# Attention in a graph kernel: ScalarE squares and sums z and the centred h in sixteen small operations a chunk, and VectorE sums none of them

## The chip, the cores and the metric

The kernel runs on one core of one Trainium2 chip. The metric is the device time of one execution in microseconds (us); less is better.

## The reference

Four layers pass messages over a graph of 100,000 nodes of 64 features and 25,000 edges; after each layer x becomes `_layernorm(x + layer(x))`. The change touches the second layer, attention, and the normalisations behind it:

```python
q = (feats @ Wq + bq).reshape(n, H, D)          # 4 heads of 16
k = (feats @ Wk + bk).reshape(n, H, D)
v = (feats @ Wv + bv).reshape(n, H, D)
score = jnp.exp(jnp.clip(jnp.sum(k[src] * q[dst], axis=-1) / SCALE, -5.0, 5.0))
wv = segment_sum(v[src] * score[..., None], dst)
z = segment_sum(score, dst)
o = (wv / (z[..., None] + 1.0)).reshape(n, OH) @ Wo + bo
h = feats @ Wf + bf + o
ln = (h - mean(h)) * rsqrt(var(h) + eps) * gamma + beta
return h + ln
```

The layer's result is added to x and normalised once more. Both normalisations need, for each row of 64 values, the sum of the squares of a centred row: of h for the first, of z (the centred sum x + h + ln) for the second.

## The kernel before, in words

The program has the stages `front` (the sort of the edges and the first layer), `attention`, `spread` and `tail`, one after the other. Each engine has its own instruction list, written by hand, and the engines meet at semaphores only.

`attention` goes over the edges in 49 chunks of 512 (`CT` = 4 groups of 128 partitions). A chunk gives 8 blocks of 64 columns on 128 partitions: 4 blocks for the rows at the edges' sources and 4 for the other ends. TensorE leaves three products for each block in the four PSUM banks `pO`, which `prods` views: columns 0 to 63 are the centred h, the next 64 are gamma's part, the last 64 the remaining part of z. There is one set of these banks, so the products of chunk n may be written only once `centre_z` of chunk n-1 has read the previous ones (`products_src` waits for `zc_r`).

All engines step through an index n; in step n

- TensorE does score(n+1) (L1438), back(n) (L1413, L1414), turn(n+3) (L1405), queries(n+2) (L1428), products_src(n) (L1444), turn_w(n) (L1433), keys_and_values(n+2) (L1422), products_own(n) (L1450, L1453);
- ScalarE does square_h(n-1) (L1480), the square root of both variances (L357), exponent(n+1) (L1509), copy_src(n+3) (L1486), square_z(n-1) (L1503), bias_q(n+2) (L1492), copy_w(n) (L1498), which hands products_own its input;
- VectorE does sum_h_squares(n-1) (L1629), variance (L353), clip(n+1) (L1612), inverse (L362 to L365), centre_z(n-1) (L1636, L1638), normalise(n) (L1592 to L1597), weigh and sum_runs of n+1 (L1616, L1624), sum_z_squares(n-1) (L1633), multiply(n+2) (L1606), spread_own(n+3) (L1584), finish(n-2) (L1647, L1648).

The 16 sums of squares of a chunk stand in `st[:, 0, :]`: columns 0 to 7 for h of chunk n-1, columns 8 to 15 for z of chunk n-2. One `variance` and one `root` serve both. The square root and the exponential are in different activation tables, so ScalarE loads a table twice in each step (once ahead of L357, once ahead of L1509). GpSimd gathers and scatters rows by indirect DMA (L1362, L1370); SyncE loads and stores the rest.

Of the kernel before, what the change touches and what calls it, by code (L numbers as in the profile page):

```python
# [8 lines left out]
ALU = mybir.AluOpType  # L9
ACT = mybir.ActivationFunctionType  # L10
AX = mybir.AxisListType
# [3 lines left out]
H = 64  # L15
# [16 lines left out]
CT = 4  # L32
# [1221 lines left out]
def attention(nc, g):  # L1254
# [6 lines left out]
    with ExitStack() as ctx:  # L1261
# [13 lines left out]
        hsq = sb("h_squares", [P, 2 * CT, H])  # L1275
        zsq = sb("z_squares", [P, 2 * CT, H])
        u = sb("u", [P, 2 * CT, H])
        zc = sb("z_centred", [P, 2, 2 * CT, H])
        st = sb("stats", [P, 5, 4 * CT])
# [13 lines left out]
        prods = pO[:, :, 0:2 * 3 * H].rearrange("p b (t w) -> p b t w", t=2)  # L1293
        by_bank = lambda ap: ap.rearrange("p (b t) h -> p b t h", b=4)
# [12 lines left out]
        back_r, wvn_r, wt_r, wc_r, src_r, ownp_r, hsq_r, u_r, zc_r, zsq_r, rows_r = (sem(n) for n in (  # L1307
            "run_turned_back", "w_rows_ready", "w_turned", "w_copied", "src_products", "own_products", "h_squared",
            "u_ready", "z_ready", "z_squared", "x2_rows_ready"))
        s_set, s_flt, s_half, s_half_copied, s_down, s_z, s_step = (sem(n) for n in (  # L1310
            "constants_ready", "floats_ready", "half_flipped", "half_copied", "flipped", "z_step", "out_step"))
        root = InverseRoot(st, sem("variance_ready"), sem("root_ready"), sem("stat_step"))
        block = ctx.enter_context(nc.Block())
        chunk = lambda i: 0 <= i < CHUNKS
# [4 lines left out]
        @block.sync  # L1319
        def _(sp):  # L1320
            def load_keep(i):
                if i >= KB:
                    sp.wait_ge(run_r, i - KB + 1)
                at = SLOTS - ROWS + i * CW
                sp.dma_start(keep[:, i % KB, :], g["keep_down"][0, at:at + CW].partition_broadcast(P)).then_inc(keep_in[i % KB], 16)

            def load_own(i):
                if i >= GB:
                    sp.wait_ge(back_r, i - GB + 1)
                slots = g["x1_slots"][asc(i) * CW:(asc(i) + 1) * CW, :].rearrange("(p t) w -> p t w", t=CT)  # L1330
                for t in range(CT):
                    sp.dma_start(cs[:, i % GB, CT - 1 - t, W:W + H], slots[:, t, XC]).then_inc(own_in[i % GB], 16)

            def store(i):
                sp.wait_ge(rows_r, i + 1)
                sp.dma_start(g["X2S"][i * CW:(i + 1) * CW, :].rearrange("(p t) h -> p (t h)", t=CT),
                             xr[:, i % OB, 0:CT, :].rearrange("p t h -> p (t h)")).then_inc(xo_out[i % OB], 16)
                sp.dma_start(g["X2BS"][i * CW:(i + 1) * CW, :].rearrange("(p t) h -> p (t h)", t=CT),
                             xr[:, i % OB, CT:2 * CT, :].rearrange("p t h -> p (t h)")).then_inc(xb_out[i % OB], 16)

            for i in range(4):
                load_own(i)
                load_keep(i)
            for n in range(-1, CHUNKS + 3):
                if chunk(n + 5):
                    load_own(n + 5)
                    load_keep(n + 5)
                if chunk(n - 3):
                    store(n - 3)
            for b in range(OB):  # L1350
                sp.wait_ge(xo_out[b], 16 * len(range(b, CHUNKS, OB)))
                sp.wait_ge(xb_out[b], 16 * len(range(b, CHUNKS, OB)))
# [121 lines left out]
        @block.scalar  # L1474
        def _(act):
            def square_h(i):
                act.wait_ge(src_r, i + 1)
                act.wait_ge(ownp_r, i + 1)
                act.wait_ge(root.variance_ready, i)
                act.activation(by_bank(hsq[:, :, :]), prods[:, :, :, 0:H], ACT.Square).then_inc(hsq_r, 1)  # L1480

            def copy_src(i):
                act.wait_ge(turned, i + 1)
                if i >= TB:
                    act.wait_ge(src_r, i - TB + 1)
                act.activation(xs[0:H, i % TB, :], pT[0:H, :], ACT.Copy).then_inc(xs_r, 1)  # L1486

            def bias_q(i):
                act.wait_ge(q_r, i + 1)
                if i >= 1:  # L1490
                    act.wait_ge(prod_r, i)
                act.activation(qb[H:P, :], pQS[H:P, :], ACT.Identity, bias=g["b_q"][H:P, 0:1]).then_inc(qb_r, 1)  # L1492

            def copy_w(i):
                act.wait_ge(wt_r, i + 1)
                if i >= TB:
                    act.wait_ge(ownp_r, i - TB + 1)
                act.activation(cat[0:H, i % TB, :], pB[0:H, :], ACT.Copy).then_inc(wc_r, 1)  # L1498

            def square_z(i):  # L1500
                act.wait_ge(zc_r, i + 1)
                act.wait_ge(root.variance_ready, i + 1)
                act.activation(zsq[:, :, :], zc[:, i % 2, :, :], ACT.Square).then_inc(zsq_r, 1)  # L1503

            def exponent(i):
                act.wait_ge(clip_r, i + 1)
                if i >= 1:
                    act.wait_ge(run_r, i)
                act.activation(vw[:, :], clipped[:, :], ACT.Exp).then_inc(exp_r, 1)  # L1509

            for n in range(FIRST, LAST):
                if chunk(n - 1):
                    square_h(n - 1)
                if 0 <= n - 1 <= CHUNKS:
                    root.root(act, n)
                if chunk(n + 1):
                    exponent(n + 1)
                if chunk(n + 3):
                    copy_src(n + 3)
                if chunk(n - 1):  # L1520
                    square_z(n - 1)
                if chunk(n + 2):
                    bias_q(n + 2)
                if chunk(n):
                    copy_w(n)

        @block.vector
        def _(dve):
# [79 lines left out]
            def clip(i):  # L1608
                dve.wait_ge(score_r, i + 1)
                if i >= 1:  # L1610
                    dve.wait_ge(exp_r, i)
                dve.tensor_scalar(clipped[:, :], pQS[0:WZ, :], -5.0, 5.0, ALU.max, ALU.min).then_inc(clip_r, 1)  # L1612

            def weigh(i):
                dve.wait_ge(exp_r, i + 1)
                dve.scalar_tensor_tensor(vw[0:H, :], pKV[0:H, :], g["b_v"][:, 0:1], vw[0:H, :], ALU.add, ALU.mult).then_inc(weigh_r, 1)  # L1616

            def sum_runs(i):
                dve.wait_ge(weigh_r, i + 1)
                if i >= 1:  # L1620
                    dve.wait_ge(run_r, i)
                if i >= 2:
                    dve.wait_ge(back_r, i - 1)
                dve.tensor_tensor_scan(run[:, i % 2, :], keep[0:WZ, i % KB, :], vw[:, :],  # L1624
                                       0.0 if i == 0 else run[:, (i - 1) % 2, CW - 1:CW], ALU.mult, ALU.add).then_inc(run_r, 1)

            def sum_h_squares(i):
                dve.wait_ge(hsq_r, i + 1)
                root.link(dve, dve.tensor_reduce(st[:, 0, 0:2 * CT], hsq[:, :, :], AX.X, ALU.add))  # L1629

            def sum_z_squares(i):
                dve.wait_ge(zsq_r, i + 1)
                root.link(dve, dve.tensor_reduce(st[:, 0, 2 * CT:4 * CT], zsq[:, :, :], AX.X, ALU.add))  # L1633

            def centre_z(i):
                dve.tensor_tensor(by_bank(u[:, :, :]), prods[:, :, :, H:2 * H], over_h(st[:, 3, 0:2 * CT]), ALU.mult).then_inc(u_r, 1)  # L1636
                dve.wait_ge(u_r, i + 1)
                dve.tensor_tensor(by_bank(zc[:, i % 2, :, :]), by_bank(u[:, :, :]), prods[:, :, :, 2 * H:3 * H], ALU.add).then_inc(zc_r, 1)  # L1638
# [11 lines left out]
            for n in range(FIRST, LAST):  # L1650
                if 0 <= n - 1 <= CHUNKS:
                    if chunk(n - 1):
                        sum_h_squares(n - 1)
                    root.variance(dve)
                if chunk(n + 1):
                    clip(n + 1)
                if 0 <= n - 1 <= CHUNKS:
                    root.inverse(dve, n)
                if chunk(n - 1):
                    centre_z(n - 1)  # L1660
                if chunk(n):
                    normalise(n)
                if chunk(n + 1):
                    weigh(n + 1)
                    sum_runs(n + 1)
                if chunk(n - 1):
                    sum_z_squares(n - 1)
                if chunk(n + 2):
                    multiply(n + 2)
                if chunk(n + 3):  # L1670
                    spread_own(n + 3)
                if chunk(n - 2):
                    finish(n - 2)
# [772 lines left out]
```

## Time and profile before

| | before |
|---|---|
| device time, median of 3 | 3918.85 us (3914.97 to 3937.01) |
| the profiled execution: its own time | 3926.22 us |
| the profiled execution: its span | 3923.8 us |
| mean granted TensorE clock, share of full speed | 0.708 |
| busy share of the span: PE, DVE, ACT, POOL | 65%, 69%, 38%, 65% |
| attention | from about 1430 us to about 2045 us of the span |

PE is TensorE's matmuls, PEld its weight loads, DVE is VectorE, ACT is ScalarE, POOL is GpSimd. Line numbers are those of the kernel before. A timeline row gives the start in us, the busy time in us, engine, line, operation, output and inputs with their shapes, and how many instructions were merged into it; in brackets stands how long the engine had been idle before it, and what ended the idle time. A full-speed clock is 2.4 GHz; 0.50 is 1.2 GHz.

### The profile page before, as it was taken

The page shows a single profiled execution, that of the slowest core. Times are in us where ns is not written, and L with a number is a line of the kernel's source. Part 1 is how long each engine was busy: PE and PEld are TensorE (multiplying, and loading weights), DVE is VectorE, ACT ScalarE, POOL GpSimd, SP SyncE. Part 2 cuts the span into 40 slices and gives each one's busy share as a digit, 9 for nine tenths or more (in the row PEclk, how much of TensorE's full clock was granted, in tenths as well). Part 3 has the DMA queues.
Part 4 walks back from the last instruction along what each step waited for, and adds up shares of the span by engine and source line. Part 5 has one row for each costly group of instructions (what it writes and reads, how often), then busy time and mean ns, then how long its engine had stood idle before and what let it go on. Part 6 is the DMA issues. An engine that isn't in the chain of part 4 may idle for free. (4 is left out here: it accounts for less than half of the span.)

```text
span 3923.8 us, 43184 instructions
## 1 busy us (share of the span) xinstructions
PE 2534.2 (65%) x12369; PEld 1796.5 (46%) x12369; DVE 2714.2 (69%) x5779; ACT 1497.0 (38%) x2672; POOL 2542.6 (65%) x2554
## 2 busy tenths in 40 slices
PE   6888888868887849999958888842222245433232
PEld 3555555544444435555537777732222234322221
DVE  6777655568887457887856877758999968633333
ACT  4555555545555525555534444422222212100000
POOL 4444444445777746666637777767777577677776
PEclk9999988886565567777769999975555555555555
DMA  4545444441222222232214444446677557411111
GB/s 125 171 166 173 166 166 145 163 170 55 62 65 69 57 55 73 79 78 73 74 37 145 146 134 128 140 152 210 221 238 238 196 182 232 126 37 38 37 38 29
DMA packets 256064, 479.08 MB, mean 122 GB/s; under 512 B 94546, under 2 KB 142004, under 8 KB 242902
## 3 DMA queue, kind: packets, MB, share of 16 engines
q1 hardware_dynamic: 173190, 375.37, 27.9%
q0 software_dynamic: 81536, 100.77, 10.7%
q8 instruction: 101, 1.65, 0.2%
q14 instruction: 133, 1.09, 0.1%
q10 hardware_dynamic: 1104, 0.20, 0.0%
HBM read 274.20 MB, written 204.95 MB: 122 GB/s over the span
## 5 line engine op out<-in xcount | busy, mean ns | idle before, releaser
L2110 POOL DMA_INDIRECT h_rows<-H,src_row x392 | 378.0, 964 | 175.1 <-issue 110.0
L866 POOL DMA_INDIRECT ends<-in_norm_x,dst_edge x196 | 193.5, 987 | 361.6 <-DMA messages<-ends 315.8
L2154 PE MATMUL pT<-ident,h_scaled 128*64 128x128 f32 x392 | 104.0, 421 | 430.5 <-DVE h_scaled L2308 430.5
L2154 PE MATMUL pT<-ident,x_src 128*64 128x128 f32 x196 | 52.0, 421 | 398.3 <-DVE x_src L2327 398.3
L2168 PE MATMUL pW<-w_biased,running 65*128 65x64 f32 x1176 | 278.1, 418 | 48.0 <-DVE running L2300 44.9
L1370 POOL DMA_INDIRECT XA<-x_rows,scat_down_x x196 | 195.6, 998 | 172.3 <-DVE x_rows L1648 122.5
L2168 PEld LDWEIGHTS pW<-w_biased,running 65*128 65x128 f32 x1176 | 265.2, 330 | 84.4 <-DVE running L2300 81.7
L2308 DVE TENSOR_TENSOR h_scaled<-h_rows,pR 128x256 f32<-128x256 f32 x98 | 40.4, 412 | 356.2 <-DMA h_rows<-H,src_row 356.2
L2154 PEld LDWEIGHTS pT<-ident,h_scaled 128*64 128x64 f32 x392 | 57.3, 169 | 452.0 <-DVE h_scaled L2308 444.7
L1362 POOL DMA_INDIRECT src_own_rows<-T,src_slot x196 | 202.5, 1033 | 90.6 <-issue 58.2
L892 POOL DMA_INDIRECT T<-x_rows,scat_dst x196 | 198.3, 1012 | 85.6 <-issue 58.0
L1753 POOL DMA_INDIRECT x_rows<-X2S,x_row x196 | 207.4, 1058 | 71.1 <-issue 56.7
L880 POOL DMA_INDIRECT rec<-messages,edge_id x196 | 193.5, 987 | 92.4 <-issue 57.0
L1761 POOL DMA_INDIRECT XA<-sum_rows,scat_src x196 | 209.0, 1066 | 59.8 <-issue 57.9
L2094 POOL DMA_INDIRECT both_ends<-XA,src_down x196 | 194.3, 992 | 71.5 <-issue 59.1
L2121 POOL DMA_INDIRECT out<-out_rows,scat_down x196 | 195.1, 996 | 63.5 <-issue 61.7
L868 POOL DMA_INDIRECT ends<-in_x_norm,src_edge x196 | 188.8, 963 | 60.5 <-issue 60.5
L2096 POOL DMA_INDIRECT both_ends<-XA,dst_down x196 | 186.1, 949 | 59.8 <-issue 59.8
L2154 PEld LDWEIGHTS pT<-ident,x_src 128*64 128x64 f32 x196 | 26.3, 159 | 411.3 <-DVE x_src L2327 383.2
L2300 DVE TENSOR_TENSOR_SCAN running<-keep_row,running,pT 64x512 f32<-64x512 f32 x144 | 182.8, 1269 | 13.2 <-PE pT L2154 12.6
L357 ACT ACT_TABLE_LOAD x146 | 187.3, 1283 | 2.7
L635 DVE TENSOR_REDUCE stats_d<-h_squares 128x16 f32<-128x1024 f32 x50 | 61.0, 1220 | 171.1 <-ACT h_squares L1149 171.0
(390 smaller groups left out, 7972.7 us busy)
## 6 DMA issues: line engine op xcount, KB each, us to landing
XA<-fill_tile SPq DMA_DIRECT2D x50, 1024.0 KB
x_and_sum<-XA SPq DMA_DIRECT2D x50, 1024.0 KB, 4.8
T<-y SPq DMA_DIRECT2D x50, 528.0 KB
x_tile<-T SPq DMA_DIRECT2D x50, 528.0 KB
x_turned<-in_x_turned SPq DMA_DIRECT2D x50, 512.0 KB
X2B<-y SPq DMA_DIRECT2D x50, 512.0 KB, 2.9
x_dense<-X2B SPq DMA_DIRECT2D x50, 512.0 KB, 6.2
out<-y SPq DMA_DIRECT2D x50, 512.0 KB, 4.9
```

Source lines behind the costliest of these rows:

```text
L866: pool.indirect_dma_start(ends[:, b, t, ND:XS], None, g["in"]["norm_x"], bass.IndirectOffsetOnAxis(g["dst_edge"][:, col], 0)).then_inc(got ...
L880: pool.indirect_dma_start(rec[:, b, t, :], None, g["messages"], bass.IndirectOffsetOnAxis(g["edge_id"][:, col], 0)).then_inc(got_r[b], 16)
L892: pool.indirect_dma_start(g["T1"], bass.IndirectOffsetOnAxis(g["scat_dst"][:, col], 0), rows[:, b, t, :], None, bounds_check=NPAD - 1, oob ...
L1362: pool.indirect_dma_start(cs[:, b, CT - 1 - t, 0:W], None, g["T1"], bass.IndirectOffsetOnAxis(g["src_slot"][:, col], 0)).then_inc(got_s[b] ...
L1370: pool.indirect_dma_start(halves(g["XA2"]), bass.IndirectOffsetOnAxis(g["scat_down_x"][:, col], 0), xr[:, b, t, :], None, bounds_check=2 * ...
L1753: pool.indirect_dma_start(rec[:, b, t, :], None, g["X2S"], bass.IndirectOffsetOnAxis(g["x2_row"][:, col], 0)).then_inc(got[b], 16)
L1761: pool.indirect_dma_start(halves(g["XA2"]), bass.IndirectOffsetOnAxis(g["scat_src"][:, col], 0), rows[:, b, t, :], None, bounds_check=2 * ...
L2094: pool.indirect_dma_start(ee[:, b, t, :], None, g["XA2"], bass.IndirectOffsetOnAxis(g["src_down"][:, col], 0)).then_inc(got_e[b], 16)
L2110: pool.indirect_dma_start(hs[:, b, t, :], None, H12[k], bass.IndirectOffsetOnAxis(g["src_row"][:, col], 0)).then_inc(got_h[k][b], 16)
L2121: pool.indirect_dma_start(g["out"], bass.IndirectOffsetOnAxis(g["scat_down"][:, col], 0), orow[:, b, t, :], None, bounds_check=NPAD - 1, o ...
L2154: last = pe.transpose(pT[m % 2][0:H, t * P:(t + 1) * P], src[:, c % 2, t, :], g["ident"][:, :])
L2168: last = pe.matmul(pW[m % 2][:, t * H:(t + 1) * H], run[:, m % 2, t * P:(t + 1) * P], w[k][:, :], start=True, stop=True)
```

## The change

ScalarE's one operation over the 512 columns of the centred h becomes eight over 64 columns each, and the one over the 512 columns of z likewise. Each of the sixteen also writes the sum of its row of squares (`accum_out`) into its own column of `st[:, 0, :]`. VectorE's two reductions are gone; `variance` waits for the two ScalarE semaphores directly, for h of chunk n-1 and z of chunk n-2.

```diff
@@ square_h
-                act.activation(by_bank(hsq[:, :, :]), prods[:, :, :, 0:H], ACT.Square).then_inc(hsq_r, 1)
+                for t in range(2 * CT):
+                    last = act.activation(hsq[:, t, :], prods[:, t // 2, t % 2, 0:H], ACT.Square, accum_out=st[:, 0, t:t + 1])
+                last.then_inc(hsq_r, 1)
@@ square_z
-                act.activation(zsq[:, :, :], zc[:, i % 2, :, :], ACT.Square).then_inc(zsq_r, 1)
+                for t in range(2 * CT):
+                    last = act.activation(zsq[:, t, :], zc[:, i % 2, t, :], ACT.Square, accum_out=st[:, 0, 2 * CT + t:2 * CT + t + 1])
+                last.then_inc(zsq_r, 1)
@@ VectorE
-            def sum_h_squares(i):
-                dve.wait_ge(hsq_r, i + 1)
-                root.link(dve, dve.tensor_reduce(st[:, 0, 0:2 * CT], hsq[:, :, :], AX.X, ALU.add))
-
-            def sum_z_squares(i):
-                dve.wait_ge(zsq_r, i + 1)
-                root.link(dve, dve.tensor_reduce(st[:, 0, 2 * CT:4 * CT], zsq[:, :, :], AX.X, ALU.add))
-
@@ VectorE's loop
                 if 0 <= n - 1 <= CHUNKS:
                     if chunk(n - 1):
-                        sum_h_squares(n - 1)
+                        dve.wait_ge(hsq_r, n)
+                    if chunk(n - 2):
+                        dve.wait_ge(zsq_r, n - 1)
                     root.variance(dve)
@@
-                if chunk(n - 1):
-                    sum_z_squares(n - 1)
```

## Rows read from the trace of the kernel before

**Rows 1.** A stretch: us, busy PE, PEld, DVE, ACT, POOL, clock, DMA share, GB/s.
```profile
1480.00:1980.00 500.00, 457.96 (x1748) 288.94 (x1746) 402.96 (x827) 263.81 (x373) 333.25 (x327) 0.77 0.28 74
```

**Rows 2.** Waits, 1480 to 1980 us: total, times, longest in us.
```profile
ACT h_squares L1480 <- PE pO L1453: 151.8, 42, 4.8
```

**Rows 3.** Timeline of TensorE, three successive chunks and one at 1803 us.
```profile
1706.17 1.57 PE L1444 MATMUL pO<-w_src_biased,x_src_turned 65*128 65x192 f32 x8 [0.44 <-DVE z_centred L1638]
...
1709.50 1.47 PE L1453 MATMUL pO<-w_mixed,w_own_turned 128*128 128x192 f32 x8
...
1714.14 1.09 PE L1428 MATMUL pQS<-w_own_turned,w_q 64*128 64x512 f32 x2 [0.61 <-DVE clipped L1612]
1716.28 2.93 PE L1444 MATMUL pO<-w_src_biased,x_src_turned 65*128 65x192 f32 x8 [1.05 <-DVE z_centred L1638]
...
1722.61 2.76 PE L1453 MATMUL pO<-w_mixed,w_own_turned 128*128 128x192 f32 x8
...
1730.00 1.57 PE L1444 MATMUL pO<-w_src_biased,x_src_turned 65*128 65x192 f32 x8 [0.41 <-DVE z_centred L1638]
...
1787.83 2.81 PE L1444 MATMUL pO<-w_src_biased,x_src_turned 65*128 65x192 f32 x8 [1.08 <-DVE z_centred L1638]
...
1803.53 2.93 PE L1444 MATMUL pO<-w_src_biased,x_src_turned 65*128 65x192 f32 x8
```

**Rows 4.** Timeline of ScalarE over one chunk.
```profile
1701.63 0.60 ACT L1480 ACTIVATE h_squares<-pO 128x512 f32<-128x512 f32 x1 [4.77 <-PE pO L1453]
...
1703.54 0.22 ACT L357 ACTIVATE stats<-stats 128x16 f32<-128x16 f32 x1
1703.77 1.28 ACT L1509 ACT_TABLE_LOAD   x1
...
1706.15 0.63 ACT L1503 ACTIVATE z_squares<-z_centred 128x512 f32<-128x512 f32 x1
1706.81 0.68 ACT L1492 ACTIVATE q_biased<-pQS,b_q 64x512 f32<-64x512 f32 x1
1708.21 0.59 ACT L1498 ACTIVATE w_own_turned<-pB 64x512 f32<-64x512 f32 x1 [0.73 <-PE pB L1433]
1711.05 0.60 ACT L1480 ACTIVATE h_squares<-pO 128x512 f32<-128x512 f32 x1 [2.24 <-PE pO L1453]
```

**Rows 5.** Timeline of VectorE over the same chunk.
```profile
1702.98 0.17 DVE L353 TENSOR_SCALAR stats<-stats 128x16 f32<-128x16 f32 x1
...
1705.43 0.69 DVE L1638 TENSOR_TENSOR z_centred<-u,pO 128x512 f32<-128x512 f32 x1
...
1712.38 0.68 DVE L1629 TENSOR_REDUCE stats<-h_squares 128x8 f32<-128x512 f32 x1
```

**Rows 6.** Stretches of 1 us, columns as in group 1.
```profile
1726.00:1727.00 1.00, 1.00 (x3) 0.10 (x2) 0.86 (x2) 0.98 (x2) 0.87 (x1) 0.73 0.71 235
...
2016.00:2017.00 1.00, 1.00 (x5) 1.00 (x5) 0.00 (x0) 0.00 (x0) 0.69 (x2) 0.66 0.30 102
```

**Rows 7.** Groups by shape, 1480 to 1980 us: busy us, mean ns, idle before.
```profile
L1629 DVE TENSOR_REDUCE stats<-h_squares 128x8 f32<-128x512 f32 x42 | 28.7, 682 | 23.4 <-ACT h_squares L1480 23.4
L1633 DVE TENSOR_REDUCE stats<-z_squares 128x8 f32<-128x512 f32 x41 | 26.9, 656 | 0.0
```

**Rows 8.** Timeline of ScalarE: two small operations with nothing to wait for.
```profile
1153.99 0.20 ACT L1193 ACTIVATE norm_dst<-rec 128x4 f32<-128x4 f32 x1
1154.09 0.19 ACT L1194 ACTIVATE norm_src<-rec 128x4 f32<-128x4 f32 x1
```

**Rows 9.** Group of one 128x64 operation of ScalarE in the tail: columns as in group 7.
```profile
L2181 ACT ACTIVATE lone_rows<-r_c 128x64 f32<-128x64 f32 x1 | 0.2, 239 | 0.0
```

**Rows 10.** Timeline of TensorE: the products of the first chunk and of the last two.
```profile
1440.61 2.93 PE L1444 MATMUL pO<-w_src_biased,x_src_turned 65*128 65x192 f32 x8
...
2010.16 2.93 PE L1444 MATMUL pO<-w_src_biased,x_src_turned 65*128 65x192 f32 x8 [2.59 <-DVE z_centred L1638]
...
2021.81 2.93 PE L1444 MATMUL pO<-w_src_biased,x_src_turned 65*128 65x192 f32 x8 [4.21 <-DVE z_centred L1638]
```

## The prediction

> **What bounds the kernel now.** I read the stretches first: where in the span the changed lines run, and who is busy there. Over 500 us of attention PE is busy 92% of the time at a mean clock of 0.77, DVE 81%, ACT 53% [rows 1]. So no engine is simply full, and the busy shares say that ScalarE has room. The waits say where: of ACT's idle time 151.8 us lie in one place, ahead of the square of h, until TensorE's products are there [rows 2]. Idle time in front of an operation is no room behind it, so the next question is who waits for the square.
>
> The timelines answer it. The products of chunk n may be written only when z of chunk n-1 is centred. From one L1444 to the next runs a loop with no slack: products (L1444 to L1453, 4.88 us from 1706.17 to the square at 1711.05), square of h, table load, root, inverse, centring of z, next L1444. The second half lasts 4.54 us: square at 1701.63, root at 1703.54, z centred at 1706.12, L1444 at 1706.17 [rows 3 to 5]. Together 9.42 us.
>
> The intervals between L1444s are 10.11 us (1706.17 to 1716.28) and 13.72 us (1716.28 to 1730.00) in turn, 23.83 us for two [rows 3]. The short one is the loop plus about 0.7 us by which VectorE is late for the square (it ended at 1711.65, the reduction starts at 1712.38) [rows 4, 5]. The long one is the same loop at half clock: L1444 takes 2.93 us, not 1.57, and L1453 2.76, not 1.47. Before the clock falls PE has stood idle 0.61 and 1.05 us in one chunk; before the chunk in which it stays up, 0.41 or 0.44 [rows 3]. It comes back near 1726.5, ten us after the start of that L1444 [rows 6]. So the end of attention is set by that loop, and how long it takes by the clock.
>
> **The change, part by part.**
>
> *VectorE loses two reductions* of 682 and 656 ns a chunk [rows 7]. That is 1.34 us less work, and worth little. In the long interval the first is already hidden: its variance ended at 1703.15, the root behind the table load began at 1703.54 [rows 4, 5]. In the short one at most the 0.7 us of lateness go. The second lies behind the centring, beside TensorE's products. The new wait for the z sums is for sums of a chunk earlier, which ScalarE writes ahead of the h squares; it costs nothing. Behind the wait for h stand variance, clip, inverse and centring, as before.
>
> *One set of eight operations.* No row shows a ScalarE operation that sums its row, so I bound it. Below: small operations start 0.10 us apart [rows 8]; 60 more columns at (630 - 195)/508 = 0.86 ns [rows 4, 8] add 0.05; so 0.15 us each and 1.3 us for eight, counting the last one's end. Above: a plain 128x64 lasts 239 ns [rows 9]; if the sum is stored by a second small operation of the same length and nothing overlaps, 0.48 us each, 3.9 us for eight. A sum exists only after the last column, so its storing cannot begin under its own operation; the next one may overlap the storing by 0.1. With 0.2 us for the storing [rows 8] that is 0.24 + 0.20 - 0.10 = 0.34 to 0.44 us. I take 0.40: S = 3.2 us against 0.60 for h and 0.63 for z. As to the number of operations: the Trainium skill, "VectorE: DVE Perf Modes", section "Two Vector instructions with no wait between them", says that a vector operation with an accumulator output is two instructions, the operation and a read of the accumulator. If ScalarE does the same, its records in the new profile will be 32 a chunk for these sums; no row here shows it. By that rule the sum below would stand; without a second instruction it would be that of rival 2.
>
> *Set h lies wholly on the loop:* nothing of it can start before L1453 has ended, and the table load for the root is behind it in ScalarE's order. +2.6 us an interval (3.2 - 0.6), at either clock.
>
> *Set z* starts when z is centred, with products_src on TensorE. Behind it on ScalarE stand bias_q and copy_w, and products_own waits for copy_w. copy_w now ends at S + 0.03 + 0.58 + 0.59 = S + 1.2, so products_own could start 1.3 us + S after z, that is at 4.5. At full clock L1453 starts 3.38 us after z (1709.50 - 1706.12): +1.1 us. At half clock it starts 6.33 us after L1444 (1722.61 - 1716.28): +0 [rows 3 to 5]. bias_q being later by 2.6 makes VectorE's q times k later (it waits for bias_q, and then ends near 4.6 after z), still ahead of TensorE's score behind L1453 (5.9 or more).
>
> *The loop afterwards:* full clock 9.42 + 2.6 + 1.1 = 13.1 us; half clock 13.72 + 2.6 = 16.3 us. Check of the engines: ACT has 2 x 3.2 + 263.81/42 - 1.2 = 11.5 us of work a chunk (42 chunks in that stretch) [rows 1], less than either. TensorE's whole work at half clock takes 15.7 us (1787.83 to 1803.53, with no wait at its end) [rows 3]: under 16.3. VectorE falls to about 8.3.
>
> *Which clock?* TensorE's idle time grows. At full clock it does about 9 us of work in 13.1: it waits some 0.9 us for copy_w, about 1 us for clip (which stands behind the later variance) and about 2 us for z. Now 0.61 + 1.05 us in one chunk bring the clock down. The last chunks of attention show longer waits: 2.59 and 4.21 us, and both L1444s behind them ran at half clock, one after the other [rows 10]. So I expect the fall in almost every chunk, ahead of or at L1444, and the products at half clock: 16.3. In one case the clock was back after less: L1444 began at 2010.16, the clock rose near 2016.7 [rows 6, 10], under the last of the products. For this and some chunks at 13.1 I take 16.0.
>
> *Sum.* First to last L1444, 48 intervals: 2021.81 - 1440.61 = 581.2 us [rows 10], mean 12.11. After: 47 x 16.0 + last one 11.65 + 2.6 = 766.3. That is +185 us. Behind the last L1444 a set of h and a set of z are on the path, each +2.6 less a reduction of 0.7: +4. Nothing of it can be taken back: the next stage begins when attention has ended. Sum +189 us: 3926.2 of the profiled execution becomes 4115; that execution is 7 us over the median, so against 3918.85 us I forecast **4108 us**.
>
> **The rivals.**
>
> 1. *The clock still alternates.* For it: that is what it does now, with the same kind of gap. Against: the gap of each chunk would be larger than the one that brings it down today. Interval (13.1 + 16.3)/2 = 14.7; 47 x 14.7 + 14.3 + 4 - 581.2 = +128: 4047 us.
> 2. *The sum is free.* Eight operations overlap like the plain ones [rows 8], S = 1.3, no second instruction. Then the loop is 10.1 and 14.4, copy_w is in time (2.6 < 3.38), and with the clock in turn as now the pair is 24.5 for 23.83: +0.33 x 48 = +16, 3935 us, within 0.5%. The Trainium skill, "ScalarE: Activation LUTs", section "What ACT_TABLE_LOAD costs", speaks for this in its figures (186 ns + 0.833 ns a column, back-to-back operations overlapping by 93 ns): as an estimate from that page 8 x 146 + 93 = 1.26 us. It is against plain operations that those figures stand; no row here shows them with a sum.
> 3. *Faster: the clock stays up.* VectorE's variance and clip come sooner once the reduction is gone, the 0.61 us ahead of L1428 goes, and TensorE no longer falls to half clock. Place: the idle time ahead of L1428 and L1444. Every interval is then 8.8 + S, and from S = 2.1 on 6.7 + 2S. At S = 1.3: 10.1, so 2.0 x 48 = -97: 3822 us. It decides below S = 2.7 us (0.33 us an operation), where the interval is 12.1; at my S even a clock that stays up gives 13.1, +53 us. Against it: 9.0 us of work in 10.1 leaves 1.1 us idle, more than the 0.44 behind which the clock holds today.
> 4. *Dearer.* The storing drains the engine and an operation takes 0.6 us: S = 4.8, half-clock loop 17.9; 5.8 x 47 + 4 + 7 = +284: 4203 us.
>
> **How the numbers follow.** Forecast (every chunk or nearly at half clock, S 2.6 to 3.9) 0.63; rival 1 0.17; rival 2 0.07; rival 3 0.03; rival 4 0.10. The bound S = 3.9 with all chunks at half clock gives 17.0: 4.9 x 47 + 8 = +238, 4157; S = 2.6 gives 15.7: +174, 4093. The range must reach to rival 1 and part of rival 4: 4015 to 4190 us leaves out 2 in 10. A difference of 0.5% (20 us) is what a measurement of this kernel can tell from none. Faster 0.03, the same 0.07, slower 0.90.
>
> **What the profile would show.** Right: L1480 and L1503 with 392 operations each and possibly as many small records; 3.2 us from the first square of h to the table load; L1444 at 2.9 us in almost every chunk, L1444 to L1444 16 us; granted clock in attention under 0.7; ACT busy there near 70%, DVE near 50%, with its idle time ahead of L353; later stages unchanged. The forecast is wrong if a set takes under 2 us (then rival 2 or 3), or if L1444 shows 1.57 us in half of the chunks (rival 1).

## The result

The changed kernel takes 4044.61 us (median of 4, 4040.27 to 4053.23), the kernel before 3921.84 us (median of 4, 3914.97 to 3937.01): ratio 1.0308, 95% interval 1.0286 to 1.0330. It is slower by 122.8 us. The forecast was 4108 us with a range of 4015 to 4190; the direction and the place were right, and the loss was forecast about half as large again as it was (+189 us).

### The profile page after: what moved, and what is told of

It reads as the page before. It is cut to its first block and busy times, and to the rows that moved or that the text cites. A ratio compares the mean times of both kernels' runs of the same rounds, so it can differ in the third digit from the quotient of the medians.

```text
span 4038.3 us, 44555 instructions
## 1 busy us (share of the span) xinstructions
PE 2641.1 (65%) x12369; PEld 1861.9 (46%) x12369; DVE 2656.7 (66%) x5681; ACT 1623.6 (40%) x4142; POOL 2532.7 (63%) x2554
## 5 line engine op out<-in xcount | busy, mean ns | idle before, releaser
L2150 PEld LDWEIGHTS pT<-ident,x_src 128*64 128x64 f32 x196 | 26.3, 159 | 411.1 <-DVE x_src L2323 382.5
L2296 DVE TENSOR_TENSOR_SCAN running<-keep_row,running,pT 64x512 f32<-64x512 f32 x144 | 182.8, 1269 | 14.1 <-PE pT L2150 13.7
```

The costliest lines, as they stand in the source:

```text
L2150: last = pe.transpose(pT[m % 2][0:H, t * P:(t + 1) * P], src[:, c % 2, t, :], g["ident"][:, :])
```

## The profile after

The same stretch as in [rows 1], columns as there:

```profile
1480.00:1980.00 500.00, 446.81 (x1434) 279.01 (x1433) 293.11 (x614) 306.76 (x1329) 276.82 (x273) 0.66 0.25 62
```

The clock in attention fell from 0.77 to 0.66. VectorE went from 81% to 59% busy and ScalarE from 53% to 61%, TensorE's matmuls from 92% to 89%: nobody is full, and the stage is longer. The first and the last L1444:

```profile
1444.37 2.93 PE L1444 MATMUL pO<-w_src_biased,x_src_turned 65*128 65x192 f32 x8
...
2144.14 2.93 PE L1444 MATMUL pO<-w_src_biased,x_src_turned 65*128 65x192 f32 x8 [5.00 <-DVE z_centred L1634]
```

That is 2144.14 - 1444.37 = 699.8 us for 581.2 in [rows 10], +118.6 us, or 14.58 us an interval for 12.11. The two profiled executions differ by 114.1 us in all (4040.27 and 3926.22 us), the medians by 122.8: the loss lies in this stage, and the few us of the rest are not resolved.

The groups of the two sets by shape, columns as in [rows 7] (lines behind the change have moved by a few: L1506 is the square of z, L1634 the centring of z, L1616 clip):

```profile
L1506 ACT ACTIVATE z_squares<-z_centred 128x64 f32<-128x64 f32 x272 | 65.5, 242 | 0.1
L1481 ACT ACTIVATE h_squares<-pO 128x64 f32<-128x64 f32 x274 | 56.7, 229 | 165.0 <-PE pO L1453 150.9 <-issue 14.1
L1481 ACT ACTIVATION_READ_ACCUMULATOR h_squares<-pO 128x1 f32 x273 | 55.2, 216 | 0.4
L1506 ACT ACTIVATION_READ_ACCUMULATOR z_squares<-z_centred 128x1 f32 x272 | 50.7, 186 | 0.0
```

Each sum is indeed a second instruction, as the Trainium skill has it for VectorE ("VectorE: DVE Perf Modes", section "Two Vector instructions with no wait between them"); here ScalarE shows it, 32 records a chunk. But the means of 229 and 216 ns don't add up, as the timeline of ScalarE shows over one chunk (compare [rows 4]):

```profile
1702.73 0.22 ACT L1481 ACTIVATE h_squares<-pO 128x64 f32<-128x64 f32 x1 [4.77 <-PE pO L1453]
1702.96 0.20 ACT L1481 ACTIVATION_READ_ACCUMULATOR h_squares<-pO 128x1 f32 x1
1703.07 0.21 ACT L1481 ACTIVATE h_squares<-pO 128x64 f32<-128x64 f32 x1
1703.18 0.19 ACT L1481 ACTIVATION_READ_ACCUMULATOR h_squares<-pO 128x1 f32 x1
1703.27 0.21 ACT L1481 ACTIVATE h_squares<-pO 128x64 f32<-128x64 f32 x1
...
1704.35 0.24 ACT L1481 ACTIVATION_READ_ACCUMULATOR h_squares<-pO 128x1 f32 x1
1704.61 1.28 ACT L357 ACT_TABLE_LOAD   x1
1705.91 0.21 ACT L357 ACTIVATE stats<-stats 128x16 f32<-128x16 f32 x1
...
1708.52 0.26 ACT L1506 ACTIVATE z_squares<-z_centred 128x64 f32<-128x64 f32 x1
1708.68 0.19 ACT L1506 ACTIVATION_READ_ACCUMULATOR z_squares<-z_centred 128x1 f32 x1
...
1710.56 0.68 ACT L1494 ACTIVATE q_biased<-pQS,b_q 64x512 f32<-64x512 f32 x1
```

The reader should look at starts, not at durations: 1703.07, 1703.18, 1703.27. The read starts 0.11 us after its square, while that still runs, and the next square 0.09 us later. The set of h takes 1702.73 to 1704.59 = 1.86 us, the set of z 1708.52 to 1710.54 = 2.02 us. Behind the set of h the table load follows at once, as forecast.

The timeline of TensorE, for [rows 3]:

```profile
1691.54 2.07 PE L1428 MATMUL pQS<-w_own_turned,w_q 64*128 64x512 f32 x2
1693.55 2.93 PE L1444 MATMUL pO<-w_src_biased,x_src_turned 65*128 65x192 f32 x8
...
1705.67 1.09 PE L1428 MATMUL pQS<-w_own_turned,w_q 64*128 64x512 f32 x2 [0.28 <-DVE clipped L1616]
1708.54 1.75 PE L1444 MATMUL pO<-w_src_biased,x_src_turned 65*128 65x192 f32 x8 [1.78 <-DVE z_centred L1634]
...
1713.69 2.77 PE L1453 MATMUL pO<-w_mixed,w_own_turned 128*128 128x192 f32 x8
...
1722.35 1.90 PE L1444 MATMUL pO<-w_src_biased,x_src_turned 65*128 65x192 f32 x8 [1.78 <-DVE z_centred L1634]
```

The waits for z, 1480 to 1980 us, before and after (total, times, longest):

```profile
PE pO L1444 <- DVE z_centred L1638: 30.7, 39, 1.1
```

```profile
PE pO L1444 <- DVE z_centred L1634: 42.6, 24, 1.9
```

The wait, at most about 1.08 us in the kernel before (its last two chunks aside), is now about 1.78 us where TensorE waits at all, and within every L1444 behind such a wait the clock falls. L1444 takes 1.69 to 2.93 us and nowhere the 1.57 us that it took in every second chunk: each one runs at least in part at half clock, and the clock then stays down to about the end of L1453 or longer. The 48 intervals are of three kinds, but for one of 15.3 us and the last one of 13.2:

- 13 take 15.0 us. In the one from 1693.55 to 1708.54 L1444 to L1453 run wholly at half clock, and 14.99 us is 13.72 + (1.86 - 0.60).
- 21 take 13.8 to 14.4 us: the clock falls within L1444, so that a part of L1444 still runs at full clock (in one of them it stays down to the next L1444).
- 12 take 15.1 to 15.4 us. There the clock falls within L1444 too, but it does not come back before the next L1444, and TensorE arrives there with no wait: the loop isn't what sets these intervals, TensorE's own work at half clock is. L1428 at 1691.54 above takes 2.07 us and not 1.09, with no wait behind it. One such stretch, columns as in [rows 1], which shows the clock at 0.50 for 23 us:

```profile
1679.50:1702.50 23.00, 23.00 (x62) 14.33 (x61) 13.05 (x24) 11.16 (x49) 11.26 (x11) 0.50 0.20 46
```

## The experiments

Theory A was the one of the prediction: the loop from one L1444 to the next sets the time, the set of h lies on it, the set of z does not, and the clock makes the delay dearer. Theory B: what counts is ScalarE's added work, of which each set has half. Each run was timed against the kernel before on the same chip; its ratio is given with a 95% interval. Clocks are those of 1480 to 1980 us.

**1. Only h summed by ScalarE.**

```diff
 square_h:  as in the change;  square_z and sum_z_squares: as before
-                        sum_h_squares(n - 1)
+                        dve.wait_ge(hsq_r, n)
```

> Only the squares of the centred h are summed by ScalarE, in eight operations; z keeps its one operation and VectorE's reduction. Theory A (the loop from one L1444 to the next decides; the set of h lies on it, the set of z beside TensorE's products): all of the loss comes back, 4035 to 4055 us, L1444 to L1444 about 14.6 us as in the changed kernel. Theory B (ScalarE's added work as such, of which each set is half): about 3980 us.

4042.02 us, ratio 1.0276 (1.0238 to 1.0314). First to last L1444 701.7 us, 14.62 an interval, clock 0.66:

```profile
1480.00:1980.00 500.00, 446.74 (x1433) 279.92 (x1433) 311.95 (x646) 259.11 (x816) 266.49 (x264) 0.66 0.26 61
```

The set of h alone makes the whole loss, within what the two intervals can tell. Theory B falls.

**2. Only z summed by ScalarE.**

```diff
 square_h and sum_h_squares: as before;  square_z: as in the change
+                    if chunk(n - 2):
+                        dve.wait_ge(zsq_r, n - 1)
                     root.variance(dve)
@@
-                if chunk(n - 1):
-                    sum_z_squares(n - 1)
```

> Only the squares of z are summed by ScalarE, in eight operations; h keeps its one operation and VectorE's reduction. Theory A: nothing is added to the loop, the products' input is ready at 2.0 + 1.2 us after z, under the 3.38 us at which they can start, and VectorE's lateness in the short interval goes: 0.7 us in every second chunk, 3900 to 3925 us. Theory B: about 3980 us.

3960.97 us, ratio 1.0089 (1.0064 to 1.0114): slower by some 35 us, where theory A said the same or a little faster, and B more. Neither range holds it. In the timeline of TensorE the full-clock interval is shorter, as A has it (9.81 us for 10.11):

```profile
1777.42 2.93 PE L1444 MATMUL pO<-w_src_biased,x_src_turned 65*128 65x192 f32 x8
1790.97 1.57 PE L1444 MATMUL pO<-w_src_biased,x_src_turned 65*128 65x192 f32 x8 [1.01 <-DVE z_centred L1640]
1803.04 1.57 PE L1444 MATMUL pO<-w_src_biased,x_src_turned 65*128 65x192 f32 x8 [0.41 <-DVE z_centred L1640]
1812.85 2.48 PE L1444 MATMUL pO<-w_src_biased,x_src_turned 65*128 65x192 f32 x8 [1.07 <-DVE z_centred L1640]
```

Only 8 of the 48 intervals are so short, where the kernel before had 20 of 10.1 to 10.2 and one of 9.4. The clock fell to 0.68:

```profile
1480.00:1980.00 500.00, 475.33 (x1612) 293.91 (x1610) 353.07 (x727) 297.18 (x915) 316.60 (x305) 0.68 0.29 70
```

The clock doesn't fall more often: between the first and the last L1444 it falls 24 times here and 25 times in the kernel before. But it stays down for longer: in 16 of the 24 falls for 20 to 24 us, over two intervals, where in the kernel before 19 of the 25 last about 10 us. In all the clock is down for 406 us, where it was 274. One such stretch:

```profile
1813.50:1837.00 23.50, 23.50 (x64) 14.99 (x63) 14.16 (x26) 10.40 (x38) 13.78 (x13) 0.50 0.23 56
```

So the lengths were computed rightly and the pattern of the clock, which I had held fixed for this run, was not.

**3. The same delay behind z, with VectorE's work kept.**

```diff
                 act.activation(zsq[:, :, :], zc[:, i % 2, :, :], ACT.Square).then_inc(zsq_r, 1)
+                act.activation(idle_out[:, :], idle_in[:, :], ACT.Square)     # 128x1400, scratch
```

> The kernel before with one more ScalarE operation of 1400 columns (1.3 us) behind the square of z, and both of VectorE's reductions kept. Summing only z on ScalarE cost 35 us. Theory R (VectorE's relief shortens the full-clock interval to 9.8 us and the waits then bring the clock down more often): this kernel keeps VectorE's work, so it is like the kernel before, 3910 to 3940 us, granted clock in attention near 0.77. Theory B' (the longer ScalarE queue behind z is the price: bias_q and copy_w late): 3955 to 3975 us, clock below 0.72.

3935.58 us beside 3930.72, ratio 1.0001 (0.9977 to 1.0024), clock 0.77, intervals of 10.1 and 13.7 in turn. The added operation lasts 1.35 us:

```profile
1710.84 0.63 ACT L1505 ACTIVATE z_squares<-z_centred 128x512 f32<-128x512 f32 x1
1711.38 1.35 ACT L1506 ACTIVATE idle_out<-idle_in 128x1400 f32<-128x1400 f32 x1
1712.75 0.68 ACT L1494 ACTIVATE q_biased<-pQS,b_q 64x512 f32<-64x512 f32 x1
```

ScalarE's longer queue behind z costs nothing. What is left for the 35 us of the run before is what this run does not have: the sums themselves and VectorE's relief. That it is the relief, through the shorter interval and the clock that stays down longer, is argued and not shown; no run takes VectorE's reduction of z away without the sums.

**4. A delay of the same length on the loop, and nothing else changed.**

```diff
                 act.activation(by_bank(hsq[:, :, :]), prods[:, :, :, 0:H], ACT.Square).then_inc(hsq_r, 1)
+                act.activation(idle_out[:, :], idle_in[:, :], ACT.Square)     # 128x1400, scratch
```

> The kernel before with one more ScalarE operation of 1400 columns (about 1.3 us from start to start) between the square of h and the table load; it touches nothing else. Theory A (it is a delay of 1.3 us on the loop, and the clock makes two of it): 4035 to 4060 us, L1444 mostly above 1.57 us. If VectorE's relief or the number of instructions had a share in the changed kernel's time, this one differs from it by more than 20 us. If the delay alone counts and the clock stays as it was: 48 x 1.3 = +62, 3984 us.

4060.92 us, ratio 1.0330 (1.0292 to 1.0367), clock 0.65, 14.78 us an interval:

```profile
1480.00:1980.00 500.00, 448.53 (x1408) 280.71 (x1408) 332.91 (x675) 259.35 (x336) 275.84 (x270) 0.65 0.25 62
```

```profile
1713.03 0.60 ACT L1482 ACTIVATE h_squares<-pO 128x512 f32<-128x512 f32 x1 [4.77 <-PE pO L1455]
1713.65 1.37 ACT L1483 ACTIVATE idle_out<-idle_in 128x1400 f32<-128x1400 f32 x1
```

One operation with no sum and no relief for VectorE gives the changed kernel's loss (ratio 1.0308; the 95% intervals overlap). A delay on the loop is enough; the accumulator, the number of instructions and VectorE are not needed for it.

**5. The clock held up: spare matmuls in TensorE's wait.**

```diff
+            def fill(count):
+                for _ in range(count):
+                    last = pe.matmul(pB[:, 384:512], ident[:, :], ident[:, :], start=True, stop=True)
+                return last
@@ for n in range(FIRST, LAST), TensorE
+                fill(2)                                  # only in the second and third kernel
                 if chunk(n + 2):
                     queries(n + 2)
+                if chunk(n):
+                    fill(6).then_inc(fill_r, 1)          # fill(4) in the second and third
@@ normalise, VectorE
+                dve.wait_ge(fill_r, i + 1)
```

The changed kernel with six of them:

> The changed kernel with six spare 128x128 matmuls a chunk (about 1.7 us at full clock) on TensorE between queries and products_src, where it waits 1.77 us for z; they go to unused columns of pB and their result is read by nobody. Theory A (half of the loss is the clock): the clock stays at full speed, the interval is the loop at full clock, 9.42 + 1.3 = 10.7 us for 14.6, less than before the change: 48 x (10.7 - 12.1) = -67, 3845 to 3880 us, granted clock above 0.95 in attention. Rival (the clock falls for another reason, or the spare work only adds): 4040 us or more.

3863.11 us, ratio to the kernel before 0.9834 (0.9803 to 0.9864). The stretch and the timeline of TensorE:

```profile
1480.00:1980.00 500.00, 457.49 (x2432) 305.65 (x2430) 387.94 (x821) 407.36 (x1786) 362.10 (x350) 0.99 0.33 78
```

```profile
1707.18 1.60 PE L1460 MATMUL pB<-ident 128*128 128x128 f32 x12
1709.02 1.57 PE L1445 MATMUL pO<-w_src_biased,x_src_turned 65*128 65x192 f32 x8 [0.24 <-DVE z_centred L1643]
...
1712.40 1.57 PE L1454 MATMUL pO<-w_mixed,w_own_turned 128*128 128x192 f32 x8
...
1716.99 1.09 PE L1429 MATMUL pQS<-w_own_turned,w_q 64*128 64x512 f32 x2 [0.46 <-DVE clipped L1625]
...
1719.86 0.43 PE L1445 MATMUL pO<-w_src_biased,x_src_turned 65*128 65x192 f32 x1 [0.24 <-DVE z_centred L1643]
```

Clock 0.99, and nearly every interval 10.84 us (1709.02 to 1719.86): the loop at full clock is 9.42 + 1.26 = 10.7, and L1454 starts 3.38 us after L1445, for 3.33 in [rows 3]: the set of z adds 0.05. Work that nobody reads made this kernel some 180 us faster than without it (3863.11 and 4044.61 us).

The kernel before, with two ahead of queries and four behind:

> The kernel before with two spare matmuls ahead of queries and four behind, in its waits of 0.61 and 1.05 us. Theory A: clock stays up, interval 10.1 us for 12.1: 3820 to 3840 us. Rival: no change, or slower by the spare matmuls at half clock, up to +50.

3855.74 us, ratio 0.9816 (0.9781 to 0.9850), clock 0.96, 10.4 us an interval. That is 0.3 more than expected: TensorE now waits only 0.45 us a chunk. The version with only z summed, with the same spare matmuls:

> Only z summed by ScalarE, and the spare matmuls of the run before. Theory A: VectorE's work is 0.66 us less than in the kernel before, so the interval is the full-clock loop itself, 9.5 us: 3790 to 3815 us, faster than the kernel before with spare matmuls by some 20 to 30 us. If VectorE's relief is worth nothing, the same as that one.

3874.13 us, ratio 0.9869 (0.9833 to 0.9905), slower than the run before and not faster by 20 to 30. Its first intervals were 9.9 to 10.0 us; then TensorE came to wait for the gathered rows, 27 times and 26.3 us between 1480 and 1980 us, a wait that the other kernels don't show there:

```profile
1582.71 2.08 PE L1406 MATMUL pT<-flip,src_own_rows 128*128 128x128 f32 x8 [2.30 <-DMA src_own_rows<-T,src_slot]
```

A chunk has eight indirect DMAs on GpSimd, most of them 1.29 us from start to start and some longer: 10.3 us or more. By this trace that is the next limit of the stage; no run changes it. Last, the kernel before with the same six behind queries as the changed kernel had:

> The kernel before with the same six spare matmuls behind queries as the changed kernel had. With the clock up in both, the difference of the two is the price of the change without the clock. Theory A: the loop is 9.4 us, VectorE's work 10.1, TensorE's with the spare ones about 10.7; so about 10.5 us an interval for 10.8: 3840 to 3865 us, up to 20 us under the changed kernel with them. If the sums cost their whole 1.3 us a chunk even at full clock, the gap is 60 us.

3872.79 us, ratio 0.9854 (0.9821 to 0.9886), clock 0.98, 10.9 us an interval, which is TensorE's own work by then. Beside it the changed kernel has 10.8. So with the clock up in both, the medians put the change between nothing (this pair, each against its own timing of the kernel before) and 7 us (the pair of 3863 and 3856 us, whose traces are 16 us apart from first to last L1444, 521.1 and 504.9); with the clock left alone it costs 123. None of these pairs is the bare loop: in both versions of the kernel before the spare matmuls leave TensorE no wait for z.

**6. How much of the set is splitting, and how much the sums.**

```diff
-                act.activation(by_bank(hsq[:, :, :]), prods[:, :, :, 0:H], ACT.Square).then_inc(hsq_r, 1)
+                for t in range(2 * CT):
+                    last = act.activation(hsq[:, t, :], prods[:, t // 2, t % 2, 0:H], ACT.Square)
+                last.then_inc(hsq_r, 1)
```

> h is squared in eight operations without a sum; VectorE reduces as before. Tells the price of splitting from that of reading the accumulator. If reading costs half of the 0.20 us an operation (its record starts 0.10 us after the square's), the set takes about 1.3 us, 0.7 more than one operation: theory A 3950 to 3985 us. If the reads are hidden behind the squares and the splitting is the whole price, the set takes 1.9 us and the time is that of the changed kernel, about 4040 us.

The set lasts 1.04 us, so splitting costs 0.44 and the eight reads 0.82 us (1.86 - 1.04):

```profile
1697.90 1.04 ACT L1481 ACTIVATE h_squares<-pO 128x64 f32<-128x64 f32 x8 [2.24 <-PE pO L1453]
```

The time was none of those expected: 3896.5 us, ratio 0.9916 (0.9880 to 0.9952), faster than the kernel before. The timeline of TensorE shows why the loss is absent, and what went wrong in my reading of [rows 3]:

```profile
1682.91 1.57 PE L1444 MATMUL pO<-w_src_biased,x_src_turned 65*128 65x192 f32 x8 [1.05 <-DVE z_centred L1640]
...
1690.88 1.09 PE L1428 MATMUL pQS<-w_own_turned,w_q 64*128 64x512 f32 x2 [0.61 <-DVE clipped L1614]
1693.02 1.57 PE L1444 MATMUL pO<-w_src_biased,x_src_turned 65*128 65x192 f32 x8 [1.05 <-DVE z_centred L1640]
...
1700.99 1.09 PE L1428 MATMUL pQS<-w_own_turned,w_q 64*128 64x512 f32 x2 [0.61 <-DVE clipped L1614]
1703.13 1.57 PE L1444 MATMUL pO<-w_src_biased,x_src_turned 65*128 65x192 f32 x8 [1.05 <-DVE z_centred L1640]
```

A delay of 0.44 us disappears in VectorE's lateness of 0.7: the interval stays 10.1. And the same waits of 0.61 and 1.05 us that stand before each fall in the kernel before are passed here at full clock four or five times in a row (clock 0.88). They are not enough to say that the clock falls.

Once more:

> h split in eight operations without sums, once more: the two delays of the same length did not repeat its gain of 0.8%. If the gain belongs to the split: 3885 to 3910 us again, ratio under 0.995. If it was a matter of how the clock fell in those executions: a ratio whose interval reaches 1, around 3930 us.

3904.77 us, ratio 0.9895 (0.9839 to 0.9951). The gain seems to be there again, but less surely than that interval says: the six executions go from 3872 to 3942 us, the ratio leaves out the two longest, and the medians of all (3904.77 and 3931.66 us) give 0.993. The clock of 0.90 is that of an execution of 3876.57 us, one of the fast ones.

Two other ways to the same delay of 0.44 us: an added operation of 400 columns behind the square, with VectorE released by the square, or by the added operation.

```diff
-                act.activation(by_bank(hsq[:, :, :]), prods[:, :, :, 0:H], ACT.Square).then_inc(hsq_r, 1)
+                act.activation(by_bank(hsq[:, :, :]), prods[:, :, :, 0:H], ACT.Square).then_inc(hsq_r, 1)   # first kernel
+                act.activation(idle_out[:, :], idle_in[:, :], ACT.Square)                     # second: then_inc here
```

> The kernel before with one more ScalarE operation of 400 columns (0.44 us from start to start) between the square of h and the table load. Theory P (splitting h without sums was faster because a delay of 0.44 us there is hidden behind VectorE's lateness and shifts the chunks so that the clock falls less often): 3880 to 3915 us, 10.1 us between most L1444s, the clock down in one chunk of four to six. Theory Q (the splitting itself helps): no gain, 3925 to 3950 us, intervals of 10.1 and 13.7 to 14.2 in turn.

> As the small delay of 400 columns, but VectorE's reduction is released by the added operation and not by the square, so that VectorE sees the same moment as with h split in eight. There the wait for z after a half-clock chunk was 1.05 us behind one of 0.22 for clip, with the small delay one of 1.54. Theory P2 (where the signal lies decides how the waits fall and with them the clock): 3880 to 3915 us, as with h split, clock in attention 0.85 or more. Theory Q (splitting itself helps): 3925 to 3950 us as with the small delay.

3933.73 us, ratio 0.9978 (0.9944 to 1.0012), clock 0.74; and 3932.80 us, ratio 1.0005 (0.9977 to 1.0032), clock 0.81. Neither repeats the gain (though single executions of 3884.5 and 3908.6 us are among them, and the first ratio leaves out the two longest of ten), and in the second one execution holds both patterns: four or five times 10.1 and then 14.3 us in some stretches, 12.7 to 14.3 in every interval in others. Theories P and P2 fall, and the times are those of theory Q. That a small delay is free is shown; what in the split form gains up to 1% is open, as all three keep the interval of 10.1 us and differ in how often the clock falls and how long it stays down.

## Why the prediction was right, and what was off

- *What bounds the stage* was read rightly: the loop over the square of h, and not any engine's busy share. Runs 1 and 4 show it with the set of h alone and with an operation whose result nobody reads. In 12 of the 48 intervals, though, TensorE's own work at half clock came last (15.1 to 15.4 us). The prediction had it at 15.7 and hidden under 16.3; with a loop of 14.99 it comes into view.
- *VectorE's relief is worth nothing here*: right for the changed kernel. With the sums of z alone the kernel became slower (run 2), which the prediction did not say.
- *The size of a set is the term that was off, and with it the forecast missed by its own sign.* The prediction called itself wrong if a set took under 2 us, and that of h did. I took 3.2 us, from "its storing cannot begin under its own operation". The records show the read starting 0.11 us after the start of its square. Measured: 1.86 us for h and 2.02 for z, between my lower end of 1.3 and 3.2.
- *Set z adds 1.1 us at full clock:* with 2.02 us in place of 3.2 the same sum gives 3.3 us, just under the 3.38; run 5 shows 0.05.
- *Loop at half clock*, forecast 16.3: 14.99. Put 1.86 for 3.2 into the same formula: 13.72 + 1.26 = 14.98.
- *The clock is down for the products of every chunk*, right: no L1444 at 1.57 us, clock 0.66. But L1444 at 2.9 us "in almost every chunk" was not: only 16 of 49 take 2.93, most 1.7 to 2.5. The allowance of 0.3 us for such chunks came out at 0.4 (14.99 to a mean of 14.58), as the balance of the 21 intervals that are shorter and the 12 that are longer. The reason I gave was too simple: waits of 0.61 and 1.05 us can pass at full clock (run 6), waits of 1.7 to 1.9 us did not in any of the changed kernel's chunks. The busy shares were off in step with the smaller set: ScalarE 61% for "near 70%", VectorE 59% for "near 50%".
- *Sum:* with the measured set and the allowance as it was, 47 x 14.7 + 11.65 + 1.3 - 581.2 = +122.7 and about +1 behind the last L1444, beside +122.8 measured. That it agrees so closely is in part luck: the trace has +118.6, and behind the last L1444 it is some 8 us shorter than the kernel before and not longer, which nothing here explains.
- *That the range held is in part luck.* The mechanism with the sets that I thought likely (2.6 to 3.9 us) gave 4093 to 4157 us, and 4044.61 is below that. It lies in the stated range because the range was drawn down to rival 1, a clock that still alternates, at 4047 us. The time is within 3 us of rival 1's and its mechanism did not happen: no L1444 ran wholly at full clock. That the smaller set comes out at the price of rival 1 is chance.
- *Rival 2* had the smaller set (1.3 us) without a second instruction. The instruction is there and the set is still nearer to its 1.3 than to my 3.2: 0.56 us off against 1.34. Without the sums the split takes 1.04 us; the figures for plain operations in the Trainium skill ("ScalarE: Activation LUTs", section "What ACT_TABLE_LOAD costs") had given 1.26 as an estimate.
- *Rival 3*, a clock that stays up, did not happen by itself. Spare matmuls made it, and its full-clock interval of 8.8 + S then gives 10.7, measured 10.84.

## What to carry to other kernels

Before work goes to an engine because it is idle, look at what waits for the operation that grows: here ScalarE had 47% of idle time and its square of h had no slack. Where TensorE's clock is below full in a stage that waits for other engines, price a delay twice, once as itself and once for what the clock makes of it, and try spare matmuls in the wait: 3863 and 3856 us are both under either original kernel. Among ScalarE operations that follow each other without a wait, one's price is its distance to the next start, not its duration.

## What the runs showed of the hardware

- A sum on ScalarE is a second instruction, and it overlaps its square: eight squares of 128x64 with sums take 1.86 us from PSUM and 2.02 from SBUF, 1.04 from PSUM without. Records of 229 and 216 ns start 0.11 and 0.09 us apart.
- Spare matmuls of 1.6 us a chunk in a wait of 1.78 us held the clock at 0.99 from 1480 to 1980 us of attention.
- With waits of about 1 us a chunk the clock showed different patterns, even within one execution: down for about 10 us once in two to six chunks, or for 20 us and more over two. Times of such kernels scatter more (3885 to 3963 us in ten executions of the small delay, against 3860 to 3864 in four of the changed kernel with spare matmuls).
